# Dense first rows beside the payload gather, dense third-layer rows beside the mean's gathers

**Trace summary.** The page is one execution under the profiler, slowest core; times in us unless marked ns, Lnnn a source line. Parts: engine busy times, 40 slices in busy tenths (PEclk is TensorE's granted clock), DMA queues, the critical chain, the costliest instruction groups (busy, mean ns, idle before and its releaser), DMA issues. The chain is left out here.

```text
span 7661.0 us, 107330 instructions
## 1 busy us (share of the span) xinstructions
PE 3942.0 (51%) x17071; PEld 2808.2 (37%) x17071; DVE 5262.3 (69%) x10055; ACT 3849.5 (50%) x10108; POOL 5131.8 (67%) x5069
## 2 busy tenths in 40 slices
PE   1000577676155555666675666566666588622222
PEld 1000455554033433444444444233333366422222
DVE  5211788888589986776887888677777688633333
ACT  0000466665089993226886666566666555411110
POOL 0576677775677617776765777577777666677777
PEclk9999888887577776666667777676666799855555
DMA  1112344444144434444554555222122399622222
GB/s 45 19 24 43 105 142 149 146 145 126 44 126 128 132 104 107 115 114 120 135 133 123 141 138 139 66 55 55 55 55 56 100 278 274 199 61 62 58 58 54
DMA packets 955526, 810.37 MB, mean 106 GB/s; under 512 B 540412, under 2 KB 688108, under 8 KB 955094
## 3 DMA queue, kind: packets, MB, share of 16 engines
q1 hardware_dynamic: 798648, 628.74, 27.0%
q0 software_dynamic: 156800, 180.84, 11.1%
HBM read 525.56 MB, written 294.03 MB: 107 GB/s over the span
## 5 line engine op out<-in xcount | busy, mean ns | idle before, releaser
L1007 POOL DMA_INDIRECT ka_two<-pairs,ka_pair_i x392 | 371.2, 947 | 284.0 <-ACT ka_pair_i L748 161.2
L1007 POOL DMA_INDIRECT ab_two<-att_rows,ab_pair_i x392 | 399.6, 1019 | 227.2 <-issue 179.3
L3071 POOL DMA_INDIRECT x_tab<-ab_out,ab_put_i x392 | 458.9, 1171 | 135.8 <-issue 135.8
L1618 POOL DMA_INDIRECT x_tab<-mb_run,mb_put_i x392 | 400.8, 1023 | 206.0 <-issue 95.4
L1007 POOL DMA_INDIRECT ga_ends<-x_tab,ga_src_i x392 | 437.0, 1115 | 139.6 <-issue 106.1
L1007 POOL DMA_INDIRECT gb_ends<-h_tab,gb_src_i x392 | 403.1, 1028 | 175.2 <-issue 109.1
L1007 POOL DMA_INDIRECT aa_ends<-x_tab,aa_src_i x392 | 386.6, 986 | 189.9 <-issue 102.5
L1007 POOL DMA_INDIRECT sa_ends<-x_tab,sa_src_i x392 | 380.1, 970 | 189.0 <-issue 115.5
L1007 POOL DMA_INDIRECT ma_ends<-in_x,ma_dst_i x392 | 413.3, 1054 | 119.6 <-issue 113.8
L3959 PE MATMUL bank<-ident,sb_pay 128*65 128x128 f32 x392 | 109.4, 434 | 741.0 <-DVE sb_pay L3846 741.0
L1007 POOL DMA_INDIRECT ma_ends<-in_x,ma_src_i x392 | 391.3, 998 | 135.2 <-issue 126.3
(11 more groups left out here) (609 smaller groups left out, 16230.5 us busy)
## 6 DMA issues: line engine op xcount, KB each, us to landing
att_rows<-aa_term SPq DMA_DIRECT2D x98, 268.0 KB
x_tab<-ma_wide SPq DMA_DIRECT2D x98, 264.0 KB
ma_xn<-in_x SPq DMA_DIRECT2D x98, 256.0 KB
h_tab<-ma_h_out SPq DMA_DIRECT2D x98, 256.0 KB, 2.5
x_tab<-ma_z_out SPq DMA_DIRECT2D x98, 256.0 KB, 2.4
mb_l_x<-x_tab SPq DMA_DIRECT2D x98, 256.0 KB, 2.8
mb_l_res<-x_tab SPq DMA_DIRECT2D x98, 256.0 KB, 2.9
x_tab<-mb_l_out SPq DMA_DIRECT2D x98, 256.0 KB, 2.1
```

The source lines that it names most:

```text
L1007: nc.gpsimd.indirect_dma_start(dst, None, table, bass.IndirectOffsetOnAxis(ap=index[:, q:q + 1], axis=0)).then_inc(sem, 16)
L1618: nc.gpsimd.indirect_dma_start(st["x1_tab"], bass.IndirectOffsetOnAxis(ap=put_i[s][:, q:q + 1], axis=0), run[s][:, q, :], None, bounds_che ...
L3071: nc.gpsimd.indirect_dma_start(st["x3_tab"], bass.IndirectOffsetOnAxis(ap=put_i[s][:, q:q + 1], axis=0), out[s][:, q, :], None, bounds_che ...
```

**Starting point.**

| | before |
|---|---|
| median of three runs | 7669.8 us (7656.56 to 7670.99) |
| profiled execution, its own time | 7662.69 us |
| its span in the trace | 7661.0 us |
| busy: TensorE (PE) / VectorE (DVE) / ScalarE (ACT) / GpSimd (POOL) | 3942.0 / 5262.3 / 3849.5 / 5131.8 us |
| granted TensorE clock, mean | 0.729 |

**Computes.**

```python
x = _layernorm(x + _L0_gnn_ref(x, edge_weight1, src, dst, ...))        # mean of neighbours
x = _layernorm(x + _L1_gnn_ref(x, ..., edge_index))                    # two gated convolutions with relu
x = _layernorm(x + _L2_gnn_ref(x, edge_index, edge_attr_16, ...))      # attention; ends in ssp(..) @ out_w, a norm, ln_g, ln_b
x = _layernorm(x + _L3_gnn_ref(x, edge_index, edge_weight, ...))       # softmax-weighted mean, twice

def _L0_gnn_ref(feat, e_feat, src, dst, W_self, b_self, W_neigh, b_neigh):
    msg = feat[src] * e_feat
    neigh_sum = jax.ops.segment_sum(msg, dst, num_segments=N_NODES)
    deg = jax.ops.segment_sum(jnp.ones((msg.shape[0],)), dst, num_segments=N_NODES)
    h_neigh = neigh_sum / jnp.maximum(deg, 1.0)[:, None]
    return feat @ W_self.T + b_self + (h_neigh @ W_neigh.T + b_neigh)
```

**Patch.** The dense rows of layers one and two move from `mean_runs` into `sort_edges`, into the loop of the payload gather (new class `FirstNodes`). The biases of two of their products, before added by VectorE, are now added by TensorE: each of the four products per chunk is followed by a second one into the same accumulator, of a matrix of ones with a matrix that has the bias in its first row. The dense third-layer rows (`LoneRows`) move from `spread_mean` into `mean_runs`; `move`, GpSimd's addition of the norm's bias to the residual rows, goes with them into the loop of the eight gathers. `mean_runs` takes its reciprocal root by Ln and Exp on ScalarE, so that both loops there use one table of functions. `spread_mean` keeps the sort, the scatter and the edge MLP. An unused method `move_here` is added.

```diff
--- before.py
+++ after.py
...
+        nodes = FirstNodes(nc, ph, st, a["x"], (bank[5], bank[2:4], bank[4], bank[6], bank[7]))
...
+            def step(t):
+                nodes.load(sp, t.ahead(2))
+                nodes.store_wide(sp, t)
+                nodes.store_z(sp, t.ahead(-2))
+                store(t)
+                nodes.store_h(sp, t)
+
+            over_ring(sp, BLOCKS, step, 2, 2, 4)
...
+            def step(t):
+                nodes.reduce(dve, t)
+                nodes.z_reduce(dve, t.ahead(-2))
+                nodes.scale(dve, t)
+                nodes.z_scale(dve, t.ahead(-2))
+                choose(t)
+                nodes.z_add(dve, t.ahead(-1))
+
+            over_ring(dve, BLOCKS, step, 2, 0, 4)
...
+            def step(t):
+                nodes.copy(act, t.ahead(1))
+                nodes.take_root(act, t)
+                nodes.z_take_root(act, t.ahead(-2))
+                put_first(t)
+                index(t.ahead(2))
+                nodes.h_copy(act, t)
+                nodes.widen(act, t)
+                nodes.h_relu(act, t)
+                nodes.squares(act, t.ahead(1))
+                nodes.h_keep(act, t)
+                nodes.z_squares(act, t.ahead(-1))
...
+            pe.wait_ge(nodes.biased, 2)
+
+            def step(t):
+                nodes.turn(pe, t.ahead(1))
+                nodes.multiply(pe, t.ahead(1))
+                nodes.h_turns(pe, t)
+                nodes.h_hide(pe, t)
+                nodes.h_rows(pe, t)
+                nodes.z_multiply(pe, t)
+
+            over_ring(pe, BLOCKS, step, 2, 1, 4)
...
+        lone = LoneRows(nc, ph, st, "l", CHUNKS, lambda n: first_node(st, n) + st["RUN"],
+                        (bank[3:5], bank[5:7], bank[7:8]))
...
+            def step(t):
+                lone.store(sp, t.ahead(-1))
+                lone.load(sp, t.ahead(7))
+                lone.load_res(sp, t.ahead(2))
+                at(load_same, t.ahead(2))
+                at(store, t.ahead(-1))
+
+            over_ring(sp, BLOCKS, step, 2, 7, 8)
...
+            def step(t):
+                lone.move(pool, t.ahead(1))
+                if t.ahead(2).inside(BLOCKS):
+                    rows_of(t.ahead(2).n, t.s)
+
+            over_ring(pool, BLOCKS, step, 2, 2, 4)
...
+            def step(t):
+                lone.sum_first(dve, t)
+                at(reduce, t.ahead(-1))
+                lone.soften(dve, t.ahead(2))
+                lone.norm(dve, t)
+                at(add, t)
+                at(scale, t.ahead(-1))
+                lone.add(dve, t.ahead(1))
+                at(scan, t.ahead(1))
+                lone.sum_second(dve, t)
+
+            over_ring(dve, BLOCKS, step, 2, 5, 6)
...
-                nc.scalar.activation(root[:], var[:], ACT.Sqrt, scale=1.0 / D, bias=st["eps"][:]).then_inc(rooted, 1)
+                nc.scalar.activation(root[:], var[:], ACT.Ln, scale=1.0 / D, bias=st["eps"][:]).then_inc(logged, 1)
+                act.wait_ge(logged, n + 1)
+                nc.scalar.activation(rstd[:], root[:], ACT.Exp, scale=-0.5).then_inc(rooted, 1)
...
+            def step(t):
+                lone.root_second(act, t.ahead(-1))
+                lone.root_first(act, t)
+                at(take_root, t.ahead(-1))
+                lone.finish(act, t.ahead(-1))
+                at(label, t)
+                at(pay, t.ahead(1))
+                at(index, t.ahead(3))
+                at(copy, t.ahead(1))
+                lone.log_part(act, t.ahead(3))
+                at(squares, t)
+                lone.square_second(act, t)
+                lone.square_first(act, t.ahead(1))
+                lone.copy(act, t.ahead(5))
+
+            over_ring(act, BLOCKS, step, 2, 5, 6)
...
+            def step(t):
+                lone.multiply(pe, t.ahead(1))
+                at(mix, t)
+                lone.turn(pe, t.ahead(5))
+                at(turn, t.ahead(1))
+                lone.join(pe, t.ahead(4))
+
+            over_ring(pe, BLOCKS, step, 2, 5, 6)
...
-            def early(t):
-                load(t.ahead(2))
-
             def step(t):
-                lone.store(sp, t.ahead(-1))
-                lone.load(sp, t.ahead(7))
-                lone.load_res(sp, t.ahead(2))
-                if t.inside(BLOCKS):
-                    mlp.load_attr(sp, t.n, t.i, t.s, t.fresh(2), last(t))
+                mlp.load_attr(sp, t.n, t.i, t.s, t.fresh(2), last(t))
                 load(t.ahead(EARLY))
 
             EARLY = 36
             mlp.load(sp)
-            for n in range(EARLY - 7):
+            for n in range(EARLY):
                 load(At(n, n // 2, n % 2, 2))
             net.shift_codes(sp)
             sp.wait_ge(net.keys_ready, 1)
@@ -1592,9 +1396,7 @@
                          ).then_inc(edge_keys, 16)
             sp.wait_ge(apart_ready, 1)
             sp.dma_start(st["src_apart"], apart[:]).then_inc(apart_out, 16)
-            over_ring(sp, BLOCKS, step, 2, 7, EARLY)
-            lone.store(sp, At(CHUNKS - 1, (CHUNKS - 1) // 2, (CHUNKS - 1) % 2, 2))
-            lone.all_stored(sp)
+            over_ring(sp, BLOCKS, step, 2, 0, EARLY)
...
-            def step(t):
-                lone.move(pool, t.ahead(1))
-                scatter(t.ahead(EARLY))
-
-            EARLY = 34
-            for n in range(EARLY - 2):
-                scatter(At(n, n // 2, n % 2, 2))
-            over_ring(pool, BLOCKS, step, 2, 2, EARLY)
+            over_ring(pool, BLOCKS, scatter, 2, 0, 2)
...
-                lone.sum_first(dve, t)
-                lone.soften(dve, t.ahead(2))
-                lone.norm(dve, t)
-                lone.add(dve, t.ahead(1))
-                if t.inside(BLOCKS):
-                    mlp.vector_before(dve, t.i, t.s, t.fresh(2))
-                    mlp.vector(dve, t.i, t.s, t.fresh(2))
-                lone.sum_second(dve, t)
-
-            over_ring(dve, BLOCKS, step, 2, 5, 6)
+                mlp.vector_before(dve, t.i, t.s, t.fresh(2))
+                mlp.vector(dve, t.i, t.s, t.fresh(2))
+
+            over_ring(dve, BLOCKS, step, 2, 0, 2)
...
-                lone.root_second(act, t.ahead(-1))
-                lone.root_first(act, t)
-                lone.finish(act, t.ahead(-1))
-                if t.inside(BLOCKS):
-                    mlp.scalar(act, t.i, t.s, t.fresh(2))
-                lone.log_part(act, t.ahead(3))
-                lone.square_second(act, t)
-                lone.square_first(act, t.ahead(1))
-                lone.copy(act, t.ahead(5))
-
-            over_ring(act, BLOCKS, step, 2, 5, 6)
-            t = At(CHUNKS, CHUNKS // 2, CHUNKS % 2, 2)
-            lone.root_second(act, t.ahead(-1))
-            lone.finish(act, t.ahead(-1))
+                mlp.scalar(act, t.i, t.s, t.fresh(2))
+
+            over_ring(act, BLOCKS, step, 2, 0, 2)
...
-                lone.multiply(pe, t.ahead(1))
-                if t.inside(BLOCKS):
-                    mlp.tensor_before(pe, t.i, t.s, t.fresh(2))
-                lone.turn(pe, t.ahead(5))
-                if t.inside(BLOCKS):
-                    mlp.tensor_after(pe, t.i, t.s, t.fresh(2))
-                lone.join(pe, t.ahead(4))
-
-            over_ring(pe, BLOCKS, step, 2, 5, 6)
+                mlp.tensor_before(pe, t.i, t.s, t.fresh(2))
+                mlp.tensor_after(pe, t.i, t.s, t.fresh(2))
+
+            over_ring(pe, BLOCKS, step, 2, 0, 2)
...
+class FirstNodes:
...
+    def scale(self, dve, t):
...
+        self.steps.turn(t.n)
+        dve.wait_ge(self.rooted, t.n + 1)
+        if not t.fresh(2):
+            dve.wait_ge(self.widened, t.n - 1)
+            dve.wait_ge(self.h_turned, t.n - 1)
+            dve.wait_ge(self.z_used, t.n - 1)
+        self.steps.then(self.nc.vector.reciprocal(self.rstd[:], self.root[:]))
+        self.nc.vector.tensor_tensor(self.x1[t.s][:], product_rows(self.out_b[t.s]), bcast(self.rstd[:], D), ALU.mult
+                                     ).then_inc(self.finished, 1)
+        self.steps.end()
+    def squares(self, act, t):
...
+        act.wait_ge(self.done, t.n + 1)
+        if not t.fresh(1):
+            act.wait_ge(self.reduced, t.n)
+        self.nc.scalar.activation(self.square[:], product_rows(self.out_b[t.s]), ACT.Square).then_inc(self.squared, 1)
+    def h_copy(self, act, t):
...
+        act.wait_ge(self.h_turned, t.n + 1)
+        if not t.fresh(1):
+            act.wait_ge(self.hidden, t.n)
+        self.nc.scalar.activation(self.h_rows_t[:], self.h_turn[:], ACT.Copy).then_inc(self.h_copied, 1)
+    def h_relu(self, act, t):
...
+        act.wait_ge(self.hidden, t.n + 1)
+        if not t.fresh(1):
+            act.wait_ge(self.h_back, t.n)
+            act.wait_ge(self.z_done, t.n)
+        self.nc.scalar.activation(self.h_t[:], self.h_bank[:], ACT.Relu, bias=self.st["b_mix1"][:]
+                                  ).then_inc(self.softened, 1)
+    def copy(self, act, t):
...
+        act.wait_ge(self.turned, t.n + 1)
+        if not t.fresh(1):
+            act.wait_ge(self.done, t.n)
```

(242 more changed lines are left out.)

280 lines of the change are left out of this document (172 added, 108 removed).

**After the run.** Run time went up by 2.3%.

The kernel after takes 7845.39 us (7839.21 to 7854.39, four runs) against 7669.46 before (the median of four runs, three of which give the 7669.8 above): ratio 1.0234, 95% interval 1.0218 to 1.0251, 176 us slower. The profiled execution has a span of 7837.5 us against 7661.0.

| stretch | before, us | after, us | difference |
|---|---|---|---|
| loop of the payload gather | 232 to 730: 498 | 232 to 1082: 850 | +352 |
| from there to `mean_runs` | 77 | 89 | +12 |
| `mean_runs` | 1090 | 1187 | +97 |
| `spread_mean`, with the barrier before it | 991 | 715 | -276 |
| the rest, not touched | 4773 | 4764.5 | -8.5 |

What follows compares the result with a forecast made beforehand. Three phases, separated by barriers, were each given a bound: TensorE's chain in the payload gather, GpSimd in `mean_runs`, the scatter in `spread_mean`. Their changes, +540 + 80 - 330 = +290 us, gave 7960 us, range 7800 to 8110.

Steps and rivals of the forecast that it cites:

- the size of TensorE's work: Payload gather: transposes, wide product and doubled product groups take TensorE 10.0 us a chunk at clock 0.80, about 8.0 at full clock.
- The waits: Payload gather: three ScalarE copies of 0.6 to 0.7 us stand inside the chain with nothing of TensorE's beside them.
- the first term: Payload gather: TensorE's in-order dense chain takes 10.1 to 12.1 us a block, likeliest 10.6, about 1040 us, 540 more.
- the second: `mean_runs`: GpSimd still sets the pace and gains the residual's addition of 1.29 us a block, about 80 us more.
- the third: `spread_mean`: dense rows leave, the scatter stays the longest work at about 6.4 us a block, 330 us less.
- The strongest way to the other side: Payload gather: TensorE overlaps better, VectorE and the choice set 6.4 us a block; 7520 us in all; faster given 0.09.

**Why the kernel got slower, and how far the prediction held.**

The kernel was forecast slower at 7960 us, with a range of 7800 to 8110, and is slower at 7845.39, 176 us over the kernel before. The main cause of the outcome is the loop of the payload gather, which went from 498 to 850 us: the dense rows of the first two layers now run in it, and TensorE's list, executed in order with three waits for ScalarE, needs 8.7 us a chunk where GpSimd's four transfers need 5.1. That was shown twice. With TensorE's bias products left out, the loop fell to 700 us, by just what TensorE had less to do (483.5 us busy instead of 635.2). With the same work in another order, a chunk's last products moved into the next chunk's wait for its first copy, it fell to 767 us.

The same rows had cost little where they were. In `mean_runs` GpSimd's eight transfers set the pace of 11.1 us a block before the change, and the chain ran beside them. The two lines of these transfers, from the trace of the kernel before, add up to 805 us of work and 255 us of gaps, 240 of them issue, in 1090 us:

```profile
L1007 POOL DMA_INDIRECT ma_ends<-in_x,ma_dst_i x392 | 413.3, 1054 | 119.6 <-issue 113.8 <-ACT ma_dst_i L999 3.4 <-PE bank L1472 2.4
L1007 POOL DMA_INDIRECT ma_ends<-in_x,ma_src_i x392 | 391.3, 998 | 135.2 <-issue 126.3 <-ACT ma_dst_i L999 7.6 <-PE bank L1472 1.2
```

A gather half as long doesn't cover the chain.

- The payload gather. The prediction had TensorE's chain as the new bound, and that held. It put a chunk at 10.1 to 12.1 us, likeliest 10.6, for 540 us more; 8.7 us and 352 more were measured, below the lower end of that term. The step that missed is the size of TensorE's work: 10.0 us at the granted clock of 0.80 that `mean_runs` had before, 8.0 at full clock, and 6.5 measured (635.19 / 98) with a granted clock of 1.00 all through. The waits were sized right: about 2.0 us from three copies, 2.2 measured ((850 - 635) / 98). So of the 1.9 us between 10.6 and 8.7, some 0.6 are the clock, which the likeliest value put below full, and 1.5 the work at full clock, less 0.2 for the waits. About half of the 1.5 us is in the products: a group with its biases was put at twice a plain group, 2.4 us at full clock, and the two groups take 2.06 and 1.96 us in the trace. Some 0.5 us more is overlap, which the sum had at nothing: three times in a chunk a group starts 0.17 us before the modelled end of the one ahead of it. The transposes and the wide product make up the rest.

  The means that the sum began with were mixtures. In `mean_runs` before the change the same group of four products took 1.12 us in one block, where the granted clock was 0.98 (1299.5 to 1308 us), and 1.91 us in the next, where it was 0.57 (1310 to 1319 us):

```profile
1302.21 1.12 PE L1515 MATMUL bank<-w_pair,ma_h_t 128*128 128x128 f32 x8
...
1314.23 1.91 PE L1515 MATMUL bank<-w_pair,ma_h_t 128*128 128x128 f32 x8
```

- `mean_runs`. GpSimd was expected to keep setting the pace and to gain the residual's addition of 1.29 us a block, 80 us in all; the phase gained 97. With that addition on VectorE it fell from 1187 to 1057 us, below the 1090 before, so GpSimd's addition accounts for the whole increase, and exchanging one set of dense rows for the other beside the gathers cost nothing more.
- `spread_mean`. It was expected to end with the scatter, four indirect transfers a block, and to be 330 us shorter; it is 273 us shorter, the barrier before it apart. The scatter does end about where it should (2983 us, 6.2 us a block). That is partly luck: four transfers of 1.5 us and an index copy of 0.67 us, the prediction's terms, make 6.7 and not its 6.4, and the copy then took 0.21 us. The term that the prediction lacked is the order of SyncE's list: the MLP's loads stood behind loads that wait for scatters, the MLP was held to the scatter's pace, 16 of its 49 groups were left when the scatter ended, and they took 88 us more. With these loads on ScalarE's queue the phase took 626 us instead of 715.
- The sum was +290 and came to +176: the first term 188 us too large, the second 17 too small, the saving of the third about 55 too large, and some 3 us left over from the stretches that no term covered. The first error was partly balanced by the other two; that the total came within 115 us owes something to this.
- The strongest way to the other side, TensorE overlapping so much that VectorE sets a block of 6.4 us in the payload gather, 7520 us in all, did not come about: VectorE is busy 570 of 850 us there, and the loop followed TensorE's work and order.

With three edits that leave no work out (a chunk's last products later, the MLP's loads on ScalarE's queue, the addition on VectorE) the kernel took 7551.56 us, 0.9862 of before (0.9845 to 0.9878). So the move of the dense rows need not be a loss: two orders of work and one choice of engine made it one. The payload gather's loop is still 269 us longer than before the change then (767 against 498); `mean_runs` and `spread_mean` pay for that. What the two edits that have a counterpart in the kernel before, the loads and the addition, would bring there was not tried.

Of the 12 us more between the payload gather and `mean_runs` about 10 are the end of the moved chain: the last chunk's dense rows are finished at 1091.8 us, 10 us behind the 1082 at which the loop is cut here. The rest is open. The granted TensorE clock in that stretch is 0.54 after and was 1.00 before, but no run separated this from other causes.

**What to carry to other kernels.**

Work is hidden beside a gather only up to the gather's own time: before moving dense work from one loop into another, compare the in-order chain of the engine that will carry it, with its waits, to the pace of the loop that it enters (8.7 against 5.1 us here), not the busy times (6.5 of the 8.7). Take the durations for that chain from blocks at one granted clock, not from means over a phase. In a chain that alternates between two engines, look for work of the neighbouring chunk to put into each wait: one moved call shortened the loop by 83 us. A load that another engine waits for should not stand in a queue's list behind a load that waits for something slow: moving it to another queue shortened the phase by 89 us.

**What the runs showed of the hardware.**

A 128x8 operation of VectorE took 1358 ns on average instead of 171 while GpSimd added a 128x512 tile (1272 ns) in the same loop; with the addition on VectorE it took 171 again. In one block of the kernel after, it runs from 1705.74 to 1707.13 us and GpSimd's addition from 1705.82 to 1707.09. So the addition cost VectorE more while it was GpSimd's (1.19 us a block of stretched work) than when VectorE did it itself (0.68 us).

In the kernel before, where GpSimd's addition ran beside the scatter, it stretched another operation of VectorE, and GpSimd's own index copy stretched in turn:

```profile
2401.60 1.28 POOL L2565 TENSOR_TENSOR mb_l_res<-mb_l_res,rows 128x512 f32<-128x512 f32 x1
2401.70 1.74 DVE L2507 TENSOR_TENSOR mb_l_weighed<-mb_l_weighed,mb_l_n_rstd 128x512 f32<-128x512 f32 x1
2402.80 0.68 POOL L1613 COPY mb_put_i<-tail_put 128x4 int32 x1
```

The same VectorE operation took 0.68 us in `mean_runs` after the change, and the copy 0.21 us in a `spread_mean` without dense rows.

The Trainium skill states, in "SBUF — State Buffer", section "SBUF: two separate sides", that VectorE and GpSimd share one pair of ports: of a GpSimd operation and a VectorE operation in a two-port mode or with two inputs in SBUF, the one that starts first has the pair for its whole instruction, and the other waits fully. The traces agree that the wait is a full one: the 128x8 operation ends 0.04 us behind GpSimd's addition, and the two-input operation 0.56 us behind it. They do not settle who starts first, since the 128x8 operation is recorded 0.08 us ahead of the addition that it waits for, and whether it runs in a two-port mode no run shows.

TensorE's granted clock was 1.00, its upper level of 2.4 GHz, throughout the new loop, in which TensorE was busy 635 of 850 us; it stayed at 1.00 with the biases left out, at 484 of 700 us. In `mean_runs` before the change it had been 0.80 with TensorE busy 767 of 1090 us, and after it, busy 580 of 1187 us, it was 0.66. A clock read from one loop did not carry over to another with much the same chain.
